# DLRM tower on one core: a new order for the work behind the table picks, with layers 2 and 3 of tiles 1 and 2 moved back

**Profile.** One profiled execution on the slowest core, in us unless ns is written; L12 is line 12 of the kernel. 1 busy time (PEld: TensorE's weight loads), 2 busy tenths in 40 slices (PEclk: granted clock), 3 DMA queues, 4 the chain that ended last, 5 costly groups with the idle time before them and its releaser, 6 DMA issues.

```text
span 115.2 us, 3725 instructions
## 1 busy us (share of the span) xinstructions
PE 103.3 (90%) x1586; PEld 87.3 (76%) x1586; DVE 70.5 (61%) x148; ACT 63.4 (55%) x144; POOL 66.2 (57%) x73
## 2 busy tenths in 40 slices
PE   4999999999999989999897698999595997978893
PEld 4757677888878859998786487988584896977790
DVE  2299999999999999940779465000856032762011
ACT  4483338998939829552769366242753542762020
POOL 3787767777777777777777677777772000001000
PEclk9999999999999999999999999999999999999999
DMA  1889999967457994222222213212222000000000
GB/s 26 261 226 263 255 248 232 231 152 221 127 162 162 360 344 132 51 63 51 54 65 60 69 46 78 58 47 68 51 51 58 5 6 0 6 6 13 5 0 4
DMA packets 8094, 12.43 MB, mean 108 GB/s; under 512 B 2341, under 2 KB 3775, under 8 KB 8078
## 3 DMA queue, kind: packets, MB, share of 16 engines
q1 hardware_dynamic: 5958, 7.97, 26.1%
q0 software_dynamic: 2080, 4.20, 14.2%
q10 hardware_dynamic: 40, 0.03, 0.1%
HBM read 11.98 MB, written 0.00 MB: 104 GB/s over the span
## 4 chain that ended last, share of the span: by engine, by line
PE 41%; POOL 22%; issue 11%; DMA 9%; ACT 7%; DVE 4%; ACTq 1%; SPq 1%
POOL rows L258 22%; PE ps_g L629 10%; PE ps L661 9%; DMA rows<-tbl,ids_sb 6%; PE ps_g L576 5%; PE ps_g L578 4%; PE ps_g L661 4%; PE ps L678 3%; PE ps_t L606 3%; DVE gram L291 3%; ACT gram L291 3%; PE ps_g L678 2%; DMA gram<-side 2%; PE ps L691 2%; DMA ids_sb<-ids 1%
## 5 line engine op out<-in xcount | busy, mean ns | idle before, releaser
L258 POOL DMA_INDIRECT rows<-tbl,ids_sb x64 | 64.7, 1011 | 20.7 <-issue 19.2
L309 DVE TENSOR_SCALAR masks<-pick_ids,row_no 125x1024 fp32r<-125x1024 f32 x42 | 29.7, 764 | 0.1
L291 DVE COPY gram<-ps_g 26x64 f32<-26x64 f32 x64 | 13.9, 216 | 21.8 <-PE ps_g L629 20.9
L563 PE MATMUL ps_g<-masks,table_hi 125*128 125x512 f32 x56 | 22.4, 400 | 0.1
L565 PE MATMUL ps_g<-masks,table_lo 125*128 125x512 f32 x56 | 21.9, 391 | 0.0
L291 ACT COPY gram<-ps_g 26x64 f32<-26x64 f32 x64 | 13.1, 204 | 11.0 <-PE ps_g L629 10.2
L629 PE MATMUL ps_g<-xt 128*26 128x27 f32 x1024 | 14.0, 192 | 4.6 <-issue 4.1
L396 ACT CAST table_hi<-table 125x1024 fp32r<-125x1024 f32 (+1 forms) x11 | 11.2, 1022 | 11.3 <-DMA table<-tbl 6.3
L629 PEld LDWEIGHTS ps_g<-xt 128*26 128x26 f32 x1024 | 11.5, 103 | 7.5 <-issue 6.2
L417 ACT COPY xt<-ps_t 128x512 f32<-128x512 f32 (+1 forms) x12 | 14.4, 1202 | 3.9 <-PE ps_t L606 3.8
L318 DVE TENSOR_TENSOR table_lo<-table,table_hi 125x1024 fp32r<-125x1024 f32 (+1 forms) x11 | 12.7, 1159 | 0.2 <-ACT table_hi L396 0.2
(11 more groups left out here) (56 smaller groups left out, 110.7 us busy)
## 6 DMA issues: line engine op xcount, KB each, us to landing
table<-tbl SPq DMA_DIRECT2D x20, 224.0 KB
rows<-tbl,ids_sb POOLq DMA_INDIRECT x64, 2.9
w_sb<-w_pairs SPq DMA_DIRECT2D x1, 1024.0 KB, 8.9
table<-tbl SPq DMA_DIRECT2D x20, 26.0 KB
h<-w_dense SPq DMA_DIRECT2D x1, 512.0 KB, 4.7
w_sb<-w SPq DMA_DIRECT2D x1, 512.0 KB, 9.7
dense_sb<-dense SPq DMA_DIRECT2D x1, 256.0 KB, 5.3
table<-tbl SPq DMA_DIRECT2D x2, 112.0 KB
```

What stands on the lines that cost most here:

```text
L258: pool.indirect_dma_start(out=rows[:, g % RING, f - a, :], out_offset=None, in_=tables[f], in_offset=bass.IndirectOffsetOnAxis(ap=ids_sb[: ...
L291: copy(gram[Q * q:Q * q + NF - 1, t % 2, :, s0:s0 + PART], block_j[:, G0 + q::NQ])
L309: dve.tensor_scalar(masks[:, w % MASKS], pick_ids[:, 2 * k:2 * k + 2], row_no[:, w:w + 1], None, ALU.is_equal).then_inc(masks_ready, 1)
L563: pe.matmul(ps, table_hi[:, u % SPLIT_SLOTS, i, c - first], masks[:, w % MASKS, i], start=(c == 0), stop=False)
```

**Timings so far.**

| | before |
|---|---|
| time, median of 3 runs | 117.15 us (116.91 to 118.19) |
| time of the profiled execution | 116.98 us |
| its span | 115.2 us |
| granted TensorE clock, mean | 1.00 |
| TensorE matmuls busy | 103.3 us (90%) |
| VectorE, ScalarE, GpSimd busy | 70.5, 63.4, 66.2 us |
| TensorE busy in 80 to 85, 85 to 90 us | 3.52, 3.72 us of 5 each |
| TensorE busy in 100 to 105, 105 to 110 us | 3.92, 4.50 us of 5 each |

**Task.**

```python
e = jnp.stack([tbl_0[ids[:, 0]], ..., tbl_25[ids[:, 25]]], axis=1)     # 512 x 26 x 128
combined = jnp.concatenate([dense[:, None, :], e], axis=1)             # 512 x 27 x 128
interactions = jnp.einsum('bfd,bgd->bfg', combined, combined)
z = jnp.concatenate([dense, interactions[:, iu0, iu1]], axis=1)        # pairs above the diagonal
h = jnp.concatenate([z, dense], axis=1)
h = jnp.maximum(h @ W_top1 + b_top1, 0.0)                              # 512 x 512
h = jnp.maximum(h @ W_top2 + b_top2, 0.0)                              # 512 x 256
y = h @ W_top3                                                         # 512 x 1
```

**Change tried.** The lists of TensorE and ScalarE behind the last picks are reordered, and one copy on VectorE changes places with a spread. On TensorE, products of tiles 1 and 2 stand earlier relative to layers 2 and 3. Layer 3 of tile 1 and layer 2 of tile 2 now stand between the products of the last tile and the last steps of its layer 1, and layer 3 of tile 2 stands before layer 2 of the last tile. Of the 14 warm-up matmuls (9 and 5) 6 are left (3 and 3). The two parts of the last tile's products stand directly behind each other. ScalarE issues no moves any more: SyncE issues all four of tiles 0 to 2, and of the last tile's four SyncE issues two and GpSimd two, instead of two, one and one.

```diff
@@ -159,9 +156,8 @@
 
         block = ctx.enter_context(nc.Block())
         MOVES = -(-MOVED // (PC - 1))
-        POOL_MOVES = range(MOVES - 1, MOVES)
-        ACT_MOVES = range(MOVES - 2, MOVES - 1)
-        SP_MOVES = [tuple(range(MOVES))] * (TILES - 2) + [(*range(MOVES - 2), MOVES - 1), tuple(range(MOVES - 2))]
+        POOL_MOVES = tuple(range(MOVES - 2, MOVES))
+        SP_MOVES = [tuple(range(MOVES))] * (TILES - 1) + [tuple(range(MOVES - 2))]
 
         TURN_AFTER = {1: 1, 2: 2, 3: 3, 4: 4, 5: 5, 7: 6, 8: 7, 9: 8}
         EARLY = len(TURN_AFTER)
@@ -367,8 +363,8 @@
             spread_part(1, 1)
             to_xt(11)
             spread_part(2, 0)
+            to_xt(13)
             spread_part(2, 1)
-            to_xt(13)
             to_xt(15)
             to_xt(17)
             spread_part(3, 0)
@@ -467,35 +463,32 @@
             last_pair_to_xt(0, 1)
             last_pair_to_xt(1, 2)
             act.wait_ge(small_in, 32)
-
             spread_part(0, 0)
+            spread_part(0, 1)
             act.wait_ge(late_half_picked, 1)
             last_pair_to_xt(2, 4)
-            spread_part(0, 1)
+            to_xt(10)
             spread_part(1, 0)
             spread_part(1, 1)
-            to_xt(10)
             relu1(0)
+            to_xt(12)
+            spread_part(2, 0)
+            relu1(1)
+            spread_part(2, 1)
+            to_xt(14)
             relu2(0)
-            to_xt(12)
             keep_y(0)
-            relu1(1)
-            spread_part(2, 0)
-            spread_part(2, 1)
-            move_short(act, 2, ACT_MOVES, short_in_act)
             relu2(1)
+            to_xt(16)
+            relu1(2)
+            spread_part(3, 0)
+            spread_part(3, 1)
             keep_y(1)
-            to_xt(14)
-            relu1(2)
-            to_xt(16)
             relu2(2)
-            spread_part(3, 0)
-            keep_y(2)
-            spread_part(3, 1)
-            move_short(act, 3, ACT_MOVES, short_in_act)
             act.wait_ge(h1_done, TILES)
             act.activation(h1[:, (TILES - 1) % 2, 0:N1 // 2].rearrange("p k b -> p (k b)"),
                            ps_g[:, 1, 0, 0:N1 // 2 * P], ACT.Relu).then_inc(h1_ready, 1)
+            keep_y(TILES - 2)
             act.wait_ge(h2_done, TILES)
             act.activation(h2[:, (TILES - 1) % 2, 0], ps_h2(TILES - 1, 0), ACT.Relu,
                            bias=b2_sb[:, 0:1]).then_inc(h2_ready, 1)
@@ -652,8 +645,6 @@
                         pe.wait_ge(gram_act, 2 * PARTS * (t + 1))
                     if i == 2:
                         pe.wait_ge(short_in[t % 2], 16 * sum(len(SP_MOVES[u]) for u in range(t % 2, t + 1, 2)))
-                        if t >= TILES - 2:
-                            pe.wait_ge(short_in_act, 16 * len(ACT_MOVES) * (t - TILES + 3))
                         if t == TILES - 1:
                             pe.wait_ge(short_in_pool, 16 * len(POOL_MOVES))
                     for n in range(N1):
@@ -714,48 +705,56 @@
 
             late = [(u, c) for u, (k, first, end) in enumerate(UNITS) if k == PAIRS - 1 and first
                     for c in range(first, end)]
-            for n, (u, c) in enumerate(late):
-                last = pick_half(u, c, 1)
+
+            def late_pick(n):
+                last = pick_half(*late[n], 1)
                 if n == len(late) - 1:
                     last.then_inc(late_half_picked, 1)
-                if n >= 1 and n < 5:
-                    part, quarter = divmod(n - 1, 2)
-                    products(0, part, quarter * PART // 2, (quarter + 1) * PART // 2)
+
+            late_pick(0)
+            late_pick(1)
+            products(0, 0)
+            late_pick(2)
+            late_pick(3)
+            products(0, 1)
+            late_pick(4)
+            late_pick(5)
             layer1(0, 0, 1)
             turn(9)
+            turn(10)
+            layer1(0, 1, 2)
             products(1, 0)
-            layer1(0, 1, 2)
             products(1, 1)
-            turn(10)
-            layer1(0, 2, PC + 1)
+            layer1(0, 2, 5)
             turn(11)
-            layer1(1, 0, 1)
+            turn(12)
+            layer1(1, 0, 2)
+            products(2, 0)
+            products(2, 1, 0, PART // 2)
+            turn(13)
+            layer1(1, 2, 5)
+            products(2, 1, PART // 2, PART)
+            turn(14)
+            layer1(2, 0, 1)
             layer2(0)
-            layer1(1, 1, 2)
-            turn(12)
+            layer1(2, 1, 2)
             layer3(0)
-            layer1(1, 2, PC + 1)
-            products(2, 0)
-            layer1(2, 0, 1)
-            products(2, 1)
+            turn(15)
             layer2(1)
-            turn(13)
-            layer1(2, 1, 2)
+            turn(16)
+            layer1(2, 2, 4)
+            turn(17)
+            layer1(2, 4, 5)
+            products(3, 0)
+            products(3, 1)
+            layer1(3, 0, 1)
             layer3(1)
-            turn(14)
-            layer1(2, 2, PC + 1)
-            turn(15)
-            turn(16)
+            warm(3)
+            layer1(3, 1, 2)
             layer2(2)
-            turn(17)
-            products(3, 0)
-            layer1(3, 0, 1)
+            warm(3)
+            layer1(3, 2, 5)
             layer3(2)
-            products(3, 1)
-            warm(WARM_COPIES)
-            layer1(3, 1, 2)
-            warm(WARM_MOVES)
-            layer1(3, 2, PC + 1)
             layer2(3)
             layer3(3)
```

More of the change, by code:

```diff
@@ L23 @@
 WARM = 4
-WARM_COPIES = 9
-WARM_MOVES = 5
 def pair_layout(nf):
@@ L148, in dlrm_tower @@
         short_in_pool = sem("short_in_pool")
-        short_in_act = sem("short_in_act")
         h1_done = sem("h1_done")
```

**After the run.** The kernel now needs 3.2% less time.

The changed kernel takes 113.55 us (median of 4 runs, 113.13 to 114.52), the kernel before 117.09 us (median of 4, 116.91 to 118.19). The ratio is 0.968, with a 95% interval from 0.961 to 0.976: 3.5 us less.

What follows compares the result with a forecast made beforehand. TensorE's list was taken to bound the stretch behind the picks, partly with padding and waits. 5.0 us gained ahead, less 0.8 and 0.4 us of tail, made 3.8 us less: 113.3 us, range 111.6 to 115.6.

Steps and rivals of the forecast that it cites:

- The last products end near 97 us instead of 102: TensorE, last tile: last transposes can run at 90 us rather than 96, so its products can end near 97 us, not 102.
- "Some 1.5 us" of waits in the middle: TensorE's middle: the 1.1 us wait before layer 3 of tile 1 and part of the issue gaps go, some 1.5 us.
- The gathers don't forbid it: The last gather starts at 86.2 us and lands about 89.7 us, so the last transposes can run at 90 us.
- leave the path ahead: TensorE ahead of the last products: about 3.1 us of layers 2 and 3, and step 0 (1.0 us), move into the tail's hole.
- The tail grows by 1.2 us: Behind the last products: copies, step 1, layer 2 of tile 2 and warm-ups about 6.2 us against 5.4; layer 3 adds 0.4.
- The moves: In the tail: the two moves GpSimd issues land behind the work there; no time was given for them.
- The forecast's way to a slower kernel: Issue gaps return at every products block, ScalarE's copies hold later steps, giving 118.3 us; slower by over 1% had chance 0.07.

**Why the prediction was right, and which steps of it were not.**

113.3 us were forecast and 113.55 us measured. The main cause of the 3.5 us is the tail's filling on top of the new middle: layer 3 of tile 1, layer 2 of tile 2, layer 3 of tile 2 and step 0 of the last layer 1 run while the last tile's products are copied and moved, in place of warm-up matmuls and waits. With the new middle this filling was worth 2 to 3%: with only the tail put back the kernel took 115.25 us, 0.989 of the kernel before instead of 0.968, and with the moves also as before 1.009 instead of 0.978. In the profiles of the last pair, both at a clock of 1.00, the filling ends the last products 4.7 us earlier (97.82 against 102.52 us) and makes the tail 2.2 us longer. On the old middle the same filling ended them only 0.8 us earlier, with a tail 2.2 us longer, and the ratio was 1.016. The other 1.1 points of the 3.2% are what the new middle and the new moves give together (0.989). No part of the change gains alone: the middle alone gave 1.009 and the moves alone 1.019. Fewer warm-ups are no cause by themselves, as TensorE waited behind them in the kernel before, 0.42 us for a copy and 0.49 us for a move.

- **The last products end near 97 us instead of 102: right, and more.** They ended at 95.45 us in the profile. The moved blocks are about 4.1 us of that (0.5, 2.0, 0.5 and 1.1 us), and TensorE's waits between 60 us and their end shrank from 5.83 to 3.77 us. The forecast's own terms, 3.1 us of layers 2 and 3, step 0 of 1.0 us and 1.5 us of waits, add up to 5.6 us, but 5.0 entered its sum.
- **"Some 1.5 us" of waits in the middle, a 1.1 us wait for ScalarE and part of the issue gaps: near in size (2.1 us measured), half right in kind.** The wait for ScalarE went. The issue gaps up to the end of the last products hardly shrank, from 3.69 to 3.41 us; they moved into one of 2.42 us. The rest of the gain is other waits, for copies.
- **The gathers don't forbid it: right.** The last one started at 86.3 us, where it had started at 86.2, and the last transposes ran at 89.09 us, so it had landed by then; the forecast put its landing at 89.7 us.
- **Moved blocks "leave the path ahead" of the last products: true only with the new middle, which the forecast didn't say.** It took moved work as removed time, whatever stood around it. With the tail alone changed, the blocks left, and TensorE waited 1.74 us for tile 2's moved rows, 1.13 us for a copy by VectorE, and 1.82 us in the last products; these ended only 0.8 us earlier. In the changed kernel tile 2's copies end at 82.7 us, 4.6 us before their moved rows are needed at 87.3 us, and other layers' work stands between the transposes:

```profile
82.40 0.32 DVE L288 COPY side<-ps_g 10x160 f32<-10x160 f32 x1
87.30 1.95 PE L652 MATMUL ps<-gram,w_sb 128*128 128x128 f32 x16
```

- **The tail grows by 1.2 us: the term of the sum that was too small.** In every kernel with the new tail it is at least 2.1 us longer. With the moves as before and a clock of 1.00 it took 15.38 us against 13.24 us before. The forecast let the copies set the pace (2.6 us). They did take 2.6 us, but TensorE reached step 1 only 4.0 us after the products, as step 0, with a gap of 1.48 us in it that was not in the sum, layer 3 and three warm-ups stand ahead of it. In the changed kernel's profile the tail took 17.25 us, as matmuls ran at clock 0.50 from about 95 to 101 us. There the products ended 6.5 us earlier (5.0 forecast) and the tail was 4.0 us longer (1.2 forecast); the two errors offset each other, so that the time was met to 0.3 us is in part luck.
- **The moves: seen only as harmless.** The two that GpSimd issues did hide behind work: nothing waits for them in the trace. Taking the move off ScalarE is also worth something in the new order: with the moves as before, its issue held ScalarE 1.54 us, layer 3 of tile 0 waited 1.61 us, and the ratio was 0.978 instead of 0.968. These intervals (0.973 to 0.983 and 0.961 to 0.976) overlap slightly; with the tail put back the same exchange gave 1.009 against 0.989, whose intervals don't. On the old middle the exchange cost time: four moves of tile 2 issued one behind the other by SyncE landed late, and layer 1 waited 1.82 us for the last.
- **The forecast's way to a slower kernel, issue gaps at every products block and late copies on ScalarE: in part it came.** In the last products the gap was 2.42 us, where the kernel before had 0.80 us ahead of their first part and 0.66 us in the second. The copies on ScalarE held nothing up: from 84 to 110 us the chain that ended last holds TensorE's own work and two issue gaps, of 2.42 and 0.80 us. The gaps reduced the gain and did not turn it.

**What to carry to other kernels.**

Before counting moved work as gained, look at what the vacated place waits for next; if a DMA or a copy ends last there, the wait takes the work's place, and the move has to come with a reordering that starts that DMA earlier. A reordering made of several parts should be priced as a whole: here parts that gave 0.9 to 1.9% more time alone gave 3% less together. A DMA issue in a compute engine's list is work of that engine (0.7 to 1.5 us on ScalarE here), and what stands behind it is late by that much.

**What the runs showed of the hardware.**

**Instruction gaps at a fixed count.** Counted from the start of the last products, TensorE stopped after 134 matmuls in the changed kernel, with the tail alone, and with step 0 put between the products (six of the 134 were then layer 1's); after 133 with the moves as before; and after 114 where 20 others stood directly ahead of the products. The next stop came 128 matmuls later (122 + 6, and 2 + 4 + 6 + 116 with step 0 between the products). Each of these matmuls has a weight load, so that is 256 instructions. In the changed kernel, the DMA view of 91.2 to 91.3 us has a transfer on an instruction queue (columns: packets, MB, share of the 16 engines):

```profile
q8 instruction: 1, 0.02, 83.4%
```

It is one packet of 0.02 MB, and 83.4% of 16 engines' 0.1 us is 1.3 us; TensorE ran out at 91.67 us and went on at 94.10 us, about 1.5 us after it ended. With the moves as before, such packets started between 93.5 and 94.0 us and between 97.5 and 98.0 us, and gaps followed from 94.13 and 98.57 us. So the gaps are read as waits for instructions; the fixed count and these times bear that out, and no run tested it by itself. An estimate from four traces: from the sixth matmul of the last products to the end of the gap 3.1 to 3.8 us passed (3.7 in the changed kernel, 3.1 with the tail alone, 3.2 with step 0 between the products, 3.8 with the moves as before), and from there to the end of the next gap 3.5 to 4.0 us. The gap is what 128 matmuls fall short of that time. A part of products runs 128 in about 1.3 us, and layer matmuls need some 0.12 us each. So slow work within the count shrinks the gap: with layer 2 ahead of the first part and step 0 between the two, the gaps were 0.77 and 0.78 us instead of one of 2.42. The Trainium skill, Advanced Engine Details and Errata, ISA Cache, has a cache line of 16KB hold 256 instructions, and gives TensorE 128KB where the other engines have 32KB; the trace agrees with the 256, and the gaps show that here the room didn't cover the products' pace.

**The clock and idle time.** In the changed kernel the clock fell after a stand of 2.42 us, in the kernel with the tail alone during one of 1.82 us; with the moves as before it stayed at 1.00 through one of 2.47 us. With the moves alone it fell at about 67 us, behind gaps of only 0.43 and 0.39 us. Four executions of the changed kernel had mean clocks of 1.000, 0.985, 0.984 and 0.970 and took 113.13, 113.45, 113.64 and 114.52 us. So the same kernel took up to 1.4 us more where the mean clock was lower. What makes the clock fall was not isolated, and that the gaps do is not shown.

**Cost of an issue.** The same kind of move took 0.71 us on SyncE, 0.55 us on GpSimd, and 0.73 or 1.54 us on ScalarE. Why ScalarE's first took twice its second was not tested.
